# A graph-attention layer on one core: where TensorE's masks and values stand in a step, and LayerNorm 2 of GpSimd in pieces

**Profiler page.** The page is one execution under the profiler, slowest core; times in us unless marked ns, Lnnn a source line. Parts: engine busy times, 40 slices in busy tenths (PEclk is TensorE's granted clock), DMA queues, the critical chain, the costliest instruction groups (busy, mean ns, idle before and its releaser), DMA issues. The chain is left out here.

```text
span 1878.5 us, 48359 instructions
## 1 busy us (share of the span) xinstructions
PE 1723.5 (92%) x17826; PEld 536.2 (29%) x17826; DVE 1412.5 (75%) x4495; ACT 1301.7 (69%) x1443; POOL 1177.6 (63%) x1113
## 2 busy tenths in 40 slices
PE   6999999899998999989998999989999899989985
PEld 3422222323222322323223232323223232222323
DVE  6878888777887788867887778867888678877600
ACT  4547777576776777667775867667776677757781
POOL 5934585567845787467855678457864678456441
PEclk9869999999999999999999999989999899999997
DMA  8710135002450035201360025300362024400000
GB/s 215 163 32 2 32 116 116 22 2 74 119 97 2 13 110 117 52 1 52 121 118 1 2 89 127 75 1 24 113 106 49 2 63 129 76 1 2 8 1 11
DMA packets 168847, 115.26 MB, mean 61 GB/s; under 512 B 139298, under 2 KB 149156, under 8 KB 168612
## 3 DMA queue, kind: packets, MB, share of 16 engines
q1 hardware_dynamic: 157860, 103.78, 22.8%
q10 hardware_dynamic: 10752, 8.39, 1.5%
HBM read 74.39 MB, written 4.19 MB: 42 GB/s over the span
## 5 line engine op out<-in xcount | busy, mean ns | idle before, releaser
L760 DVE CUSTOM_DVE_ANT_0 masked_out<-ring_ps,row_mask 128x512 bf16<-128x512 f32 x2048 | 1300.3, 687 | 253.3 <-PE ring_ps L957 215.5
L725 ACT ACTIVATE probs<-score_ps,score_scale 128x1024 f32<-128x1024 f32 x1024 | 1089.7, 1111 | 373.5 <-PE score_ps L1124 368.6
L517 POOL TENSOR_TENSOR probs<-probs,keep 128x1024 int32<-128x1024 int32 x256 | 604.5, 2361 | 329.8 <-ACT probs L725 320.3
L1020 PE MATMUL pv_ps<-probs,v_ones 128*17 128x512 f32 x4096 | 548.9, 609 | 33.4 <-POOL probs L517 33.4
L957 PE MATMUL ring_ps<-k_stack,q_stack 51*64 51x512 f16 x4096 | 512.3, 397 | 14.8 <-DVE row_max L760 10.2
L1124 PE MATMUL score_ps<-q_stack,k_stack 51*64 51x512 f16 x4096 | 427.7, 400 | 41.2 <-ACT probs L725 1.1
L1111 PE MATMUL score_ps<-mask_t,ident_bf 64*64 64x512 bf16 x3072 | 317.2, 393 | 30.2 <-ACT q_x L673 13.5
L957 PEld LDWEIGHTS ring_ps<-k_stack,q_stack 51*64 51x64 f16 x4096 | 167.8, 106 | 323.1 <-DVE row_max L760 147.3
L1124 PEld LDWEIGHTS score_ps<-q_stack,k_stack 51*64 51x64 f16 x4096 | 117.5, 104 | 357.0 <-PE score_ps L1111 347.4
L760 DVE DVE_READ_ACCUMULATOR2_ANT row_max<- 128x1 f32 x2048 | 169.8, 83 | 0.0
L1111 PEld LDWEIGHTS score_ps<-mask_t,ident_bf 64*64 64x64 bf16 x3072 | 92.1, 105 | 269.3 <-ACT probs L725 119.1
(11 more groups left out here) (106 smaller groups left out, 1002.3 us busy)
## 6 DMA issues: line engine op xcount, KB each, us to landing
adj_in<-adj SPq DMA_DIRECT2D x128, 512.0 KB, 3.9
xnT_dram<-attn ACTq DMA_DIRECT2D x8, 256.0 KB, 3.9
mask_t<-row_mask SPq DMA_TRANSPOSE x128, 3.3
xq<-xnT_dram ACTq DMA_DIRECT2D x8, 256.0 KB, 2.6
x_res<-x ACTq DMA_DIRECT2D x8, 256.0 KB, 4.4
out<-rows ACTq DMA_DIRECT2D x8, 256.0 KB, 2.6
w_sb<-L_gnn_w SPq DMA_DIRECT2D x2, 256.0 KB
probs<-x SPq DMA_DIRECT2D x1, 256.0 KB, 2.6
```

Of the source, the lines that this page charges most:

```text
L517: nc.gpsimd.tensor_tensor(view, view, keep[:, KEPT.index(m), :].unsqueeze(1).broadcast_to([128, 2, TILE]), ALU.mult).then_inc(probs_masked, 1)
L725: nc.scalar.activation(probs[:, (2 * g + n) % SLOTS, :], score_ps[:, half:half + 2, :].rearrange("p a n -> p (a n)"), ACT.Exp, scale=score ...
L760: nc.vector.tensor_tensor_reduce(out=masked_out[:, place % 3, :], in0=ring_ps[:, place % 3, :], in1=row_mask[:, j, ch * 512:(ch + 1) * 512 ...
L1020: last = nc.tensor.matmul(pv_ps[32 * k:32 * k + HD + 1, :], v_ones[:, block_of(g, b), 2 * p + a, :], probs[:, (2 * g + b) % SLOTS, a * TIL ...
```

**Old kernel.**

| | before |
|---|---|
| median of 3 runs | 1884.87 us |
| lowest to highest | 1881.31 to 1890.25 us |
| the profiled execution | 1880.29 us, span 1878.5 us |
| granted TensorE clock, mean | 0.965 |
| TensorE matmul busy | 1723.5 us (92%) |
| VectorE busy | 1412.5 us (75%) |
| ScalarE busy | 1301.7 us (69%) |
| GpSimd busy | 1177.6 us (63%) |

**Computes.**

```python
# x: (4096, 128), adj: (4096, 4096) int32, 8 heads of 16, feed-forward width 512
qkv = layer_norm(x, g1, be1) @ w_qkv
q, k, v = split(qkv)                                   # (n, 8, 16) each
scores = einsum('nhd,mhd->hnm', q, k) * SCALE
scores = where(adj != 0, scores, -inf)
attn = softmax(scores, axis=-1)
x = x + einsum('hnm,mhd->nhd', attn, v).reshape(n, 128) @ w_proj + b_proj
h2 = layer_norm(x, g2, be2)
return x + gelu(h2 @ w1 + b1) @ w2 + b2
```

**Patch.** TensorE's order in a step is no longer one for all. In even steps that do not follow a q or an up fill, the first two row units come first, then both masks, then both scores. In odd steps nothing changes but the wait for the first half of score_ps, which now stands behind the first two row units. In steps that follow a q or an up fill ("late") the values come behind the first scores and ahead of the second block's masks, and the second scores behind all row units. GpSimd's LayerNorm 2 of the tile before, one block at step 12 ahead of the masking, becomes six pieces at steps 12, 13, 14, 15, 16 and 18, each behind that step's masking. Fills and the store move by one to three steps.

```diff
--- before.py
+++ after.py
@@ -67,13 +67,13 @@
 
 
 
-UP_STEPS = [17 + 2 * f for f in range(FC)]
-ACT_FILLS = {15: ("h2t", 0), 16: ("h2t", 1), 28: ("q", 0), 32: ("q", 1), 35: ("q", 2), 40: ("q", 3)}
+UP_STEPS = [19 + 2 * f for f in range(FC)]
+ACT_FILLS = {16: ("h2t", 0), 17: ("h2t", 1), 31: ("q", 0), 34: ("q", 1), 37: ("q", 2), 41: ("q", 3)}
 ACT_FILLS.update({g: ("up", f) for f, g in enumerate(UP_STEPS)})
 for _p in range(1, PAIRS + 1):
     ACT_FILLS.update({QUARTER * _p - 12: ("shift", _p % PAIRS, 0), QUARTER * _p - 2: ("shift", _p % PAIRS, 1)})
 DVE_FILLS = {4: ("sums", PAIRS - 1), 5: ("back", PAIRS - 1), 6: ("proj", 0), 7: ("proj", 1)}
-DVE_FILLS.update({29 + s: ("down", s) for s in range(SUB)})
+DVE_FILLS.update({30 + s: ("down", s) for s in range(SUB)})
 for _p in range(PAIRS - 1):
     DVE_FILLS.update({QUARTER * (_p + 1) + 4: ("sums", _p), QUARTER * (_p + 1) + 5: ("back", _p)})
 SPLITS = {}
@@ -84,8 +84,8 @@
 X_STEP = 2
 PROJ_STEP = 7
 LN2_STEP = 8
-APPLY_STEP = 12
-STORE_STEP = 33
+POOL_LN2 = [12, 13, 14, 15, 16, 18]
+STORE_STEP = 34
 XQ_STEP = 44
 SEEN_STEP = 50
 
@@ -539,15 +539,16 @@
                 settled(pool)
                 nc.gpsimd.tensor_tensor(hidden[:, f, :], z, hidden[:, f, :], ALU.mult).then_inc(gelu_done, 1)
 
-            def root2(i):
+            def layer_norm2(i, k):
 
                 first = (i - 1) * ROOT_OPS
-                pool.wait_ge(ln2_step, (i - 1) * LN2_STEPS + LN2_STATS)
-                settled(pool)
-                for k in range(NEWTON):
-                    if k > 0:
+                if k < NEWTON:
+
+                    if k == 0:
+                        pool.wait_ge(ln2_step, (i - 1) * LN2_STEPS + LN2_STATS)
+                    else:
                         pool.wait_ge(root_step, first + 4 * k)
-                        settled(pool)
+                    settled(pool)
                     nc.gpsimd.tensor_tensor(newton[:, :], rstd[:, :], rstd[:, :], ALU.mult).then_inc(root_step, 1)
                     pool.wait_ge(root_step, first + 4 * k + 1)
                     settled(pool)
@@ -558,23 +559,23 @@
                     pool.wait_ge(root_step, first + 4 * k + 3)
                     settled(pool)
                     nc.gpsimd.tensor_tensor(rstd[:, :], rstd[:, :], newton[:, :], ALU.mult).then_inc(root_step, 1)
-                pool.wait_ge(root_step, first + ROOT_OPS)
-                settled(pool)
-                for s in range(SUB):
-                    nc.gpsimd.tensor_scalar(rows2[:, s, :], x_res[:, s, :], mean_var[:, s, 0:1], rstd[:, s:s + 1],
-                                            ALU.subtract, ALU.mult).then_inc(ln2_applied, 1)
-
-                pool.wait_ge(ln2_applied, (i - 1) * (SUB + 1) + SUB)
-                settled(pool)
-                nc.gpsimd.tensor_tensor(x_res[:, :, :], x_res[:, :, :],
-                                        b2_rows[:, :].unsqueeze(1).broadcast_to([128, SUB, DIM]), ALU.add)\
-                  .then_inc(ln2_applied, 1)
+                elif k < NEWTON + 2:
+                    pool.wait_ge(root_step, first + ROOT_OPS)
+                    settled(pool)
+                    for s in range(2 * (k - NEWTON), 2 * (k - NEWTON) + 2):
+                        nc.gpsimd.tensor_scalar(rows2[:, s, :], x_res[:, s, :], mean_var[:, s, 0:1], rstd[:, s:s + 1],
+                                                ALU.subtract, ALU.mult).then_inc(ln2_applied, 1)
+                else:
+
+                    pool.wait_ge(ln2_applied, (i - 1) * (SUB + 1) + SUB)
+                    settled(pool)
+                    nc.gpsimd.tensor_tensor(x_res[:, :, :], x_res[:, :, :],
+                                            b2_rows[:, :].unsqueeze(1).broadcast_to([128, SUB, DIM]), ALU.add)\
+                      .then_inc(ln2_applied, 1)
 
             def body(i, par, b, c, d):
                 bcd = b, c, d
                 for g in range(STEPS):
-                    if d and g == APPLY_STEP:
-                        root2(i)
                     if d and c and g - 1 in UP_STEPS:
                         bend(i, bcd, UP_STEPS.index(g - 1))
                     if d and c and g - 3 in UP_STEPS:
@@ -584,6 +585,8 @@
                         mask_probs(i - 1, made_by(i - 1), STEPS - 1)
                     if c and g >= 1 and pool_step(g - 1):
                         mask_probs(i, bcd, g - 1)
+                    if d and g in POOL_LN2:
+                        layer_norm2(i, POOL_LN2.index(g))
                     if c and g in SPLITS and (b or SPLITS[g][0] > 0):
                         split_max(i, bcd, g, *SPLITS[g])
                     if b and g in Q_ADDS:
@@ -732,7 +735,7 @@
                         act.wait_ge(bent_done, 2 * ((i - 1) * FC + f) + 2)
                         nc.scalar.activation(bent[f % 2], bent[f % 2], ACT.Tanh).then_inc(tanh_done, 1)
                     if d and g == STORE_STEP:
-                        act.wait_ge(row_taken, made(ROWS, i, bcd, DVE_PLACE[32]))
+                        act.wait_ge(row_taken, made(ROWS, i, bcd, DVE_PLACE[33]))
                         act.dma_start(tile_of(out_view, i - 1), rows2[:, :, :]).then_inc(out_stored, 16)
                     if d and g == SEEN_STEP:
                         act.wait_ge(out_stored, i * 16)
@@ -1102,8 +1105,6 @@
                     score_turn(i, bcd, SCORE_PLACE[g, n])
                     if p == 0 and m % PER_C == 0:
                         pe.wait_ge(mask_in[m // PER_C], (i + 1) * (16 * SUB))
-                    if plain:
-                        return
                     upper, lower = slice(0, 64), slice(64, 128)
                     odd_from = ((block_before(m), lower), (m, upper)) if shifted(m) else ((m, upper), (m, lower))
                     for bank, to, (source, keys) in ((even, upper, (m, upper)), (even, lower, (m, lower)),
@@ -1115,7 +1116,9 @@
                 def scores(g, n):
 
                     p, m, even, odd, plain = block(g, n)
-                    if not plain:
+                    if plain:
+                        score_turn(i, bcd, SCORE_PLACE[g, n])
+                    else:
                         pe.wait_ge(masks_set, i * MASKED + masked_before(g, n) + 1)
                     first = K_FIRST + 128 * (m % 4)
                     for bank, rows, at in ((even, slice(0, KROWS), first),
@@ -1126,21 +1129,42 @@
                                                     q_stack[par][rows, p, :], start=plain, stop=True)
                     last.then_inc(score_full, 1)
 
-                for g in range(STEPS):
-                    if c:
-                        masks(g, 0)
-                    for x in range(UNITS // 2):
-                        row(g, x)
-                    if c:
-                        scores(g, 0)
-                        masks(g, 1)
-                        scores(g, 1)
-                    for x in range(UNITS // 2, UNITS):
-                        row(g, x)
+                def values(g):
                     if g < LAG and d:
                         weigh_values(i - 1, made_by(i - 1), STEPS - LAG + g)
                     if g >= LAG and c:
                         weigh_values(i, bcd, g - LAG)
+
+                for g in range(STEPS):
+                    late = g - 1 in act_fills and act_fills[g - 1][0] in ("q", "up")
+                    if late and c and not pool_step(g):
+                        masks(g, 0)
+                    for x in range(UNITS // 2):
+                        row(g, x)
+                    if late:
+
+                        if c:
+                            scores(g, 0)
+                        values(g)
+                        if c:
+                            masks(g, 1)
+                        for x in range(UNITS // 2, UNITS):
+                            row(g, x)
+                        if c:
+                            scores(g, 1)
+                    elif c and pool_step(g):
+                        scores(g, 0)
+                        masks(g, 1)
+                        scores(g, 1)
+                    elif c:
+                        masks(g, 0)
+                        masks(g, 1)
+                        scores(g, 0)
+                        scores(g, 1)
+                    if not late:
+                        for x in range(UNITS // 2, UNITS):
+                            row(g, x)
+                        values(g)
                     if g in act_fills:
                         act_fill(i, bcd, g, act_fills[g])
                     if g in dve_fills:
```

**Effect.** Run time went down by 3.0%.

| | before | after |
|---|---|---|
| median, same chip | 1883.09 us | 1828.23 us |
| lowest to highest | 1880.05 to 1890.25 us | 1825.37 to 1829.41 us |
| ratio, 95% interval | | 0.9701 (0.967 to 0.9732) |
| span of the profiled execution | 1878.5 us | 1827.0 us |
| TensorE matmul busy | 1723.5 us | 1691.0 us |

The kernel is 3% faster, 54.9 us. That is inside the range (1772 to 1845), and 26 us above the time that was named.

A forecast was written before the change was run, and what follows sets the result against it. TensorE was taken to bound the kernel, with some slack in VectorE and ScalarE. Terms of 44, 25 and 20 us sum to 89 us off 1884.87, about 1796; with some lost to VectorE, 1802 us, range 1772 to 1845.

The forecast's parts named there:

- LayerNorm 2 of GpSimd in pieces: TensorE's stall before the values: 33 us of stalls and 1.5 us of slow matmuls in each of 7 tiles go, 44 us.
- the late steps: 56 steps behind a q or up fill: values fill the 0.53 us wait, 0.9 us possible, half taken, 25 us.
- both masks first: Other even steps, 25 in each of 8 tiles: a second mask group hides about 0.2 us; 0.1 us each taken, 20 us.
- 6 us held back: Whole kernel: some of the gain runs into VectorE, so 1802 us was named instead of about 1796.
- VectorE as what eats the rest: Other even steps: VectorE's four row units of 0.62 us, with the wait for ScalarE's second bank, eat part of 0.2 us.
- The rival: Even steps: first scores behind second masks' wait idle ScalarE, 0.5 us in 200 steps, 100 us, about 1896 us; slower 0.04.
- ScalarE might cap it: Steps behind an up fill: of 7.46 us between up fills ScalarE works more than 6, so half the gain is taken.

**Why the prediction's time was near and one of its three terms was wrong.**

The prediction said three things: LayerNorm 2 of GpSimd in pieces takes away a stall of TensorE (44 us), values ahead of the second masks in steps behind a q or an up fill (the late steps) win 25 us, both masks first in the other even steps wins 20 us; with 6 us held back it gave 1802 us for 1828 us measured. Two of the three held. The time stayed inside the range because the range was wide enough to lose the third.

**The main cause of the gain is the stall ahead of the values, and its term was right (44 us forecast, 46 us measured).** In the kernel before, GpSimd ran LayerNorm 2 in one block of 9 us ahead of a masking of 3 us that TensorE's values need. GpSimd's first and last instruction of the block, and the masking:

```profile
579.63 0.20 POOL L551 TENSOR_TENSOR newton<-rstd 128x4 f32<-128x4 f32 x1 [0.81 <-DVE rstd L894]
...
587.56 1.26 POOL L569 TENSOR_TENSOR x_res<-x_res,b_rows 128x512 f32<-128x512 f32 x1 [0.18 <-POOL rows L564]
588.91 0.62 POOL L509 TENSOR_SCALAR keep<-mask_t 128x512 int32<-128x512 bf16 x1
589.71 2.34 POOL L517 TENSOR_TENSOR probs<-probs,keep 128x1024 int32<-128x1024 int32 x1 [0.17 <-issue]
```

TensorE stood still for 4.7 us in each of 7 tiles, 33.4 us in all, and 0.8 us after. With LayerNorm 2 in pieces, the fills moved and TensorE's order untouched, the kernel took 1831.3 us against 1877.1 us, 45.8 us less. With the new order and LayerNorm 2 back in one block the stall was 33.9 us again and the kernel took 1867.4 us; the fills stood at their new steps there too, so that moving them is not what wins. The stretch from step 12 to step 17 went from 26.2 to 18.2 us a tile. The stall costs more than its length, as the forecast said, since TensorE ran at half clock behind it. The busy time of the engines, with the granted clock as the last but two of the columns, in the stall and behind it in the kernel before:

```profile
core 0: us, PE busy (x) PEld busy (x) DVE busy (x) ACT busy (x) POOL busy (x), PEclk, DMA share, GB/s
588.00:592.00 4.00, 0.00 (x0) 0.00 (x0) 0.76 (x4) 0.53 (x1) 3.74 (x3) 0.59 0.00 0
592.00:596.00 4.00, 3.82 (x28) 0.90 (x32) 1.02 (x3) 1.39 (x3) 3.36 (x4) 0.56 0.03 6
```

TensorE stood still, and the granted clock fell from 2.4 to 1.2 GHz within the stall (mean 0.59) and stayed there for most of the 4 us after (0.56). From the first to the last of the 8 tiles the kernel before ran 51 us at the lower clock, all of it in and behind these stalls, and the changed kernel 14 us (worked out from the clock records of the two traces). The Trainium skill (TensorE: Matmul & The Clock Gate, Part 1, What's actually happening) has it that the throttled clock is the default and that activity releases it. By that, a wait of TensorE also costs the slow matmuls behind it; this trace agrees, with a value group of 1.91 us for 1.05 us.

**Both masks first was right as well (20 us forecast, 18 to 19 us measured).** With the masks of these even steps back in the old order the kernel's ratio to before was 0.9803 against 0.9701. With the late steps in the old order, on one chip, both masks first took the kernel from 1831.3 to 1813.3 us. An even step wins 0.10 us of the 0.24 us that the second group of masks hides behind the completion of the first. The wait of the weights of row units for VectorE grows from 279 to 377 us meanwhile, part of it under running matmuls. The forecast had named VectorE as what eats the rest; that fits, but no run tells VectorE's part from that of the wait for ScalarE's second bank. The rival, that first scores behind this wait would lose 100 us, did not come: ScalarE's own waits for scores were 360.0 us in all, against 368.6 us before.

**The step that failed is the gain of the late steps: 25 us forecast, a loss of about 8 us measured.** With these steps alone in the old order the ratio was 0.9657 against 0.9701. With the masks in the old order as well, on one chip, the late order took the kernel from 1831.3 to 1841.0 us, a loss of 9.7 us. Of the forecast's terms 64 us are left without this one; with the loss it is 56 us, and 54.9 us were measured. The three runs of one chip add up alike: 45.8 us for the pieces, 18.1 us for masks first, less 9.7 us, are 54 us. Two things were wrong in the late steps' term.

- The forecast counted the wait of 0.53 us ahead of the second masks as time that values could fill, and took half of the 0.9 us that it put on each of 56 steps, because ScalarE might cap it. In the kernel before, masks waited for a fill to be emptied 43 times, 24.7 us in all. Behind the up fill of step 23, ScalarE caps nearly all of it. Once it starts on the fill it runs 3.8 us without a break (bias, square, tanh, two exponentials), and the second masks of the step after the late one cannot start before. They start 3.84 us after it in the old order and 3.87 us in the new one (3.85 and 3.87 us with VectorE's row maxima cut to half their columns). Filling the wait moves it one step down: from this up fill to the next are 7.17 us in the old order and 7.05 us in the new one (7.03 and 7.06 us with VectorE cut). The Trainium skill names ScalarE's queue strictly first in, first out (TensorE: Matmul & The Clock Gate, Part 1, Architectural detail: the array is 16× 32×32, not 1× 128×128); the trace with VectorE cut agrees in that the exponential behind the fill that started at 796.64 us began at 798.32 us, after the fill's three instructions. Other late steps came out otherwise. Step 20 with the one after it won 0.44 us. In steps 22 and 38 another fill of 1 us stands behind the q or up fill already, and the new order cost 0.5 us in each.
- It did not ask what the values themselves wait for when they come early. Where a pair of heads begins (the change moved a q fill to step 34, so step 35 is late), they need ScalarE's copy of the pair before, and TensorE stood still for 1.27 us. With step 35 alone in the old order the kernel took 1816.6 us against 1826.0 us of the changed one: 9.3 us, as much as the whole loss of the late order. Steps 35 and 36 account for 7.4 us of it in the timelines; the changed kernel's trace also has more drops of the clock (last section).

VectorE was suspected of taking back the late steps' gain, because a wait of 0.47 us for it stands behind them. With its row maxima cut to half their columns, the late order took 1781.8 us and the old one 1763.3 us. The late order then loses 18.5 us, so that VectorE is not the cap. Step 35 accounts for 8.5 us of that (1.22 us a tile). The rest, 1.4 us a tile, stands in the timelines mostly in steps 20 to 23 (0.5 us) and in 38 and 39 (0.8 us); why it is there was not tested. At full length the late order loses 1.3 us a tile without the slower clock. Nor did a run shorten ScalarE's work, so that ScalarE as the cap is read from the timelines, and shown there for the fill of step 23 alone.

Open stays whether LayerNorm 2 in one block behind the masking would do as well as the six pieces. It was not tried.

**What to carry to other kernels.**

- A stall of an engine behind another engine's block of small work was the surest gain in this list of waits. Here it was a few events with a long longest time (33.4 us in 8), and it went in full when the block was put in pieces behind what the other engine needs, and the slow clock behind it went too.
- Before work is moved into a wait, follow the buffer that is waited for one step further. If the engine that frees it has no idle time from there to the next buffer that is waited for, the wait only moves, even where that engine idles elsewhere (here ScalarE stood idle for about 0.9 us just ahead of each such fill). And ask what the moved work waits for at its edges (here the first values of a pair), for one such place cost 9.3 us here.

**What the runs showed that was not expected.**

TensorE's clock also fell where TensorE had no stall. In three of six inner tiles of the changed kernel, step 21 took 6.7 us in place of 5.1 us. The kernel after, around such a place:

```profile
core 0: us, PE busy (x) PEld busy (x) DVE busy (x) ACT busy (x) POOL busy (x), PEclk, DMA share, GB/s
385.00:391.00 6.00, 5.80 (x65) 2.33 (x64) 3.95 (x12) 5.28 (x8) 4.15 (x3) 0.96 0.01 4
391.00:394.50 3.50, 3.50 (x14) 0.66 (x10) 1.48 (x6) 1.00 (x1) 0.05 (x1) 0.58 0.00 0
394.50:400.00 5.50, 4.96 (x78) 1.74 (x77) 3.83 (x10) 4.35 (x6) 3.25 (x4) 1.00 0.01 1
```

TensorE was busy for 5.80 of the 6.00 us before, then the mean granted clock was 0.58 over 3.5 us of full work, which is 1.2 GHz for most of it, and the value group there took 1.91 us in place of 1.05 us. In the run with the late steps in the old order the clock shows no such place at all between the first and the last tile, in the one without step 35 one, in the changed kernel four. Each of them costs some 1.6 us. The changed kernel was traced twice (four such places each time) and the others once, so that it is not shown that the order is what makes them. What the clock reacts to there, no run here tells.
